# Ones matmuls, a reordered first key block, and an earlier gate fold in a gated cross-attention kernel

**Trace summary.** The page is one execution under the profiler, slowest core; times in us unless marked ns, Lnnn a source line. Parts: engine busy times, 40 slices in busy tenths (PEclk is TensorE's granted clock), DMA queues, the critical chain, the costliest instruction groups (busy, mean ns, idle before and its releaser), DMA issues.

```text
span 304.0 us, 6136 instructions; the slowest of 8 cores (298.1 to 304.0 us)
## 1 busy us (share of the span) xinstructions
PE 264.6 (87%) x2441; PEld 201.8 (66%) x2441; DVE 258.5 (85%) x425; ACT 210.6 (69%) x202; POOL 211.1 (69%) x163
## 2 busy tenths in 40 slices
PE   0596899999999997877788888888888899899996
PEld 0595688888888884434455555555555698688885
DVE  1969988999899889999899999999899976676641
ACT  3323524444544459999989999999999886866641
POOL 9639576777777559889978888889978964322220
PEclk9999999999999999999799999999799897999999
DMA  6899158544377443688849774444400029993000
GB/s 159 231 381 278 23 125 180 109 106 105 82 150 135 106 99 85 78 144 178 205 88 206 171 183 81 83 82 84 83 0 2 2 65 302 328 344 131 2 2 17
DMA packets 22403, 39.65 MB, mean 130 GB/s; under 512 B 4195, under 2 KB 16886, under 8 KB 21750
## 3 DMA queue, kind: packets, MB, share of 16 engines
q1 hardware_dynamic: 14342, 32.03, 43.4%
q10 hardware_dynamic: 8032, 7.23, 9.9%
HBM read 29.11 MB, written 8.32 MB: 123 GB/s over the span
## 4 chain that ended last, share of the span: by engine, by line
PE 47%; DVE 34%; POOL 7%; ACT 6%; issue 2%; DMA 1%; SPq 1%; DVEq 0%; POOLq 0%; ACTq 0%
DVE s L1142 23%; POOL pT L510 6%; PE pt L776 5%; PE pacc L1004 5%; ACT e L629 3%; PE pk L85 3%; PE pk L86 3%; PE pk L87 3%; PE pv L85 3%; PE pv L86 3%; PE pv L87 3%; PE ps L844 3%; PE pgu L85 2%; PE pgu L87 2%; PE pgu L86 2%; PE pw L872 2%
## 5 line engine op out<-in xcount | busy, mean ns | idle before, releaser
L1142 DVE TENSOR_SCALAR_CACHE_REDUCE s<-ps 128x1024 f32<-128x1024 f32 (+2 forms) x112 | 117.3, 1107 | 2.6 <-PE ps L844 2.1
L510 POOL TENSOR_SCALAR pT<-words 128x2048 bf16<-128x2048 uint8 (+1 forms) x56 | 87.3, 1577 | 8.6 <-ACT words L636 4.3
L629 ACT ACTIVATE e<-s,bias,sq 128x6404 uint8<-128x6404 f32 x15 | 86.0, 5730 | 1.6 <-POOL bias L479 0.8
L844 PE MATMUL ps<-kT,qT 128*128 128x512 bf16 (+2 forms) x208 | 63.4, 384 | 16.7 <-DVE s L1142 11.6
L557 ACT ACTIVATE vT<-pv,bv 128x512 f32<-128x512 f32 (+1 forms) x25 | 15.7, 677 | 42.8 <-PE pv L87 42.8
L449 POOL TENSOR_TENSOR kr<-kq 128x1024 f32<-128x1024 f32 (+1 forms) x13 | 24.3, 1873 | 27.3 <-DVE kq L1093 27.2
L844 PEld LDWEIGHTS ps<-kT,qT 128*128 128x128 bf16 x208 | 13.8, 99 | 39.1 <-DVE s L1142 32.1
L85 PE MATMUL pk<-wkv_hi,ctx_hi 128*128 128x256 f32 x94 | 30.8, 327 | 3.3 <-DVE kint L1086 3.3
L889 PEld LDWEIGHTS po<-v,pT 128*128 128x128 bf16 (+1 forms) x832 | 26.6, 96 | 9.7 <-POOL pT L510 6.3
L872 PEld LDWEIGHTS pw<-ident,e 128*128 128x128 f32 x184 | 24.3, 150 | 11.1 <-issue 2.8
L872 PE MATMUL pw<-ident,e 128*128 128x128 f32 x184 | 30.0, 289 | 1.0 <-DVE s L1142 0.6
(11 more groups left out here) (199 smaller groups left out, 617.6 us busy)
## 6 DMA issues: line engine op xcount, KB each, us to landing
w<-in_experts SPq DMA_DIRECT2D x16, 768.0 KB, 10.8
kT<-kT_parts SPq DMA_DIRECT2D x13, 600.4 KB, 6.6
vT<-in_ctx SPq DMA_DIRECT2D x11, 512.0 KB, 10.7
kT_parts<-turned ACTq DMA_DIRECT2D x11, 384.0 KB, 6.9
kT_parts<-turned ACTq DMA_DIRECT2D x11, 240.0 KB, 4.9
kT<-turned SPq DMA_DIRECT2D x36, 48.0 KB, 4.5
wkv<-in_Wkv SPq DMA_DIRECT2D x2, 256.0 KB, 5.1
vT<-in_ctx SPq DMA_DIRECT2D x2, 256.0 KB, 4.7
```

The lines of the kernel that those rows point to most:

```text
L510: nc.gpsimd.tensor_scalar(*unpacking(u % 2, g), 1.0, 0.0, ALU.mult, ALU.add).then_inc(unpacked, 1)
L629: nc.scalar.activation(e8[:, u % 2, :], s[:, u % 2, :], ACT.Exp, bias=bias[:, u % 2:u % 2 + 1], scale=sq[:, u:u + 1], accum_out=sums[:, u: ...
L844: mm = nc.tensor.matmul(ps[:, piece_buffer(u, c), b - a:b - a + m], qT[:, u, :], kT[:, u % NEAR, b:b + m], start=True, stop=True)
L1142: nc.vector.tensor_scalar(s[:, j, a:a + w], ps[:, piece_buffer(u, c), 0:w], 1.0, None, ALU.mult, ALU.max, accum_out=smax[:, j, c:c + 1]).t ...
```

**Timings so far.**

| what | us |
|---|---|
| median of 3 runs (304.75 to 305.01) | 304.76 |
| the profiled execution, its own time | 305.85 |
| its span on the slowest core, 7 | 304.0 |
| spans of all cores | 298.1 to 304.0 |
| PE busy, of the span | 264.6 (87%) |
| DVE busy | 258.5 (85%) |
| ACT busy | 210.6 (69%) |
| POOL busy | 211.1 (69%) |

**Task.**

```python
k, v = split(ctx @ Wkv + bkv)            # 6,404 context rows, 16 heads of 16
q = layernorm(x) @ Wq + bq
q, k, v = int8_fake_quant(q, k, v)       # q, k by row and head, v by column
attn = uint8_fake_quant(softmax(q @ k.T / 4))
x = x + tanh(g_xattn) * ((attn @ v) @ Wp + bp)
x = x + tanh(g_ffn) * moe(layernorm(x))  # 64 experts, top 8, one shared expert
```

**Patch.** TensorE runs 40 and then 30 matmuls of ones into an unread bank ahead of the first block. The bias load, the identity and x move from SyncE's queue to ScalarE's; the bias is split on GpSimd in rows 0, 32 and 64; the first block's four tiles go in order, with a semaphore after the second, and VectorE quantises them in two halves. The norm of x comes ahead of the quantising, and its square root's table is loaded at the start. The clearing of kT is divided between GpSimd and VectorE. In heads 0 to 3 each score piece but the first has 4, 4, 4 or 2 ones matmuls ahead of it, written to the piece's own buffer, which the scores then overwrite. Ones also go before the turns of head 14 and between the last weighings. The fold of the gate and the scaling of Wp leave GpSimd's loop over heads 8 and 9 for places before the heads.

```diff
+FILL = [4, 4, 4, 2] + [0] * (H - 4)
 # SyncE
-sp.dma_start(bk, io["bkv"][:, 0:D].broadcast_to([PARTS, D])).then_inc(bk_in, 16)
-sp.dma_start(ident[:, :], io["eye"]).then_inc(bk_in, 16)
-sp.dma_start(x[:, :], io["x"]).then_inc(x_in, 16)
 # GpSimd
+pool.tensor_scalar(bk3[0:1, :], hi[0:1, :], 1.0, 0.0, ALU.mult, ALU.add).then_inc(bk3_ready, 1)
+for at in (slice(32, 64), low):
+    pool.tensor_tensor(bkr[at, :], bk[at, :], hi[at, :], ALU.subtract).then_inc(bsteps, 1)
+pool.wait_ge(bsteps, 2)
+pool.tensor_scalar(bk3[32:33, :], mid[32:33, :], 1.0, 0.0, ALU.mult, ALU.add).then_inc(bk3_ready, 1)
+pool.tensor_tensor(bk3[low, :], bkr[low, :], mid[low, :], ALU.subtract).then_inc(bk3_ready, 1)
-pool.memset(kT[:, 0:2, :]...)
 split_low(0)
-pool.memset(kT[:, 2, :].bitcast(U32), 0).then_inc(made, 1)
+pool.memset(kT[:, 0, :].bitcast(U32), 0).then_inc(made, 1)
 split_low(1)
 split_low(2)
+pool.memset(kT[:, 1, :].bitcast(U32), 0).then_inc(made, 1)
...
+if c == NC - 1:
+    pool.tensor_scalar(bp[:, :], bp[:, :], tgates[:, 0:1], 0.0, ALU.mult, ALU.add).then_inc(xb_ready, 1)
+    pool.tensor_tensor(bp[:, :], bp[:, :], x[:, :], ALU.add).then_inc(xb_ready, 1)
 split_keys(c)
...
 if n in (0, 3):
+    pool.tensor_scalar(wps[:, k, :], wp[:, k, :], sv[:, k:k + 1], 0.0, ALU.mult, ALU.add).then_inc(wps_ready, 1)
     make_bias(k)
-if u == SPARE:
-    fold_gate()
-if u == SPARE + 1:
-    scale_wp()
 # ScalarE
+act.dma_start(bk, io["bkv"][:, 0:D].broadcast_to([BKROWS, D])).then_inc(bk_in, 16)
+act.dma_start(ident[:, :], io["eye"]).then_inc(ident_in, 16)
+nc.scalar.activation(ln2[:, 1:2], ones[:, 0:1], ACT.Sqrt)
 nc.scalar.copy(wkv_hi[:, :, 0:D], wkv[:, :, 0:D]).then_inc(w_hi, 1)
+act.dma_start(x[:, :], io["x"]).then_inc(x_in, 16)
 split_high(0)
+act.wait_ge(qsteps, VAR1)
+nc.scalar.activation(ln[:, 1:2], ln[:, 0:1], ACT.Sqrt).then_inc(root, 1)
 split_high(1)
 # TensorE
+stay_awake(40, pq[:, 0:P])
 pe.wait_ge(w_lo, 1)
+stay_awake(30, pq[:, 0:P])
 project_k(0)
...
+for _ in range(FILL[u] if c else 0):
+    nc.tensor.matmul(ps[:, piece_buffer(u, c), 0:P], ones[:, :], ones[:, :], start=True, stop=True)
...
 for g in range(WG):
+    stay_awake(4, spare)
     turn_packed(H - 2, g)
...
 weigh(u, n)
+if u == H - 2 or n == 0:
+    stay_awake(5, spare)
 # VectorE
+nc.vector.memset(kT[:, 2, :].bitcast(U32), 0).then_inc(made_dve, 1)
 weights_low(0)
 split_low(0)
-q.then(nc.vector.tensor_tensor(bkr, bk, hi, ALU.subtract))
...
+normalise_x()
+finish_h()
+split_low(1)
+dve.wait_ge(k_half, 1)
+quantise_first(0).then_inc(ksteps, 1)
+weights_low(1)
+dve.wait_ge(k_ready, 1)
+quantise_first(1).then_inc(k_taken, 1)
+split_low(2)
```

More of the change, by code:

```diff
@@ L34 @@
 PARTS = 3
+BKROWS = 32 * (PARTS - 1) + 1
 QR = PARTS * HD
@@ L55 @@
 BEFORE = 4
-SPARE = 8
 SETS = 9
@@ L63 @@
 QMIN = 1e-8
-VAR1, VAR2 = 7, 6
+VAR1, VAR2 = 3, 6
 def last_axis(ap, n):
@@ L203, in program @@
             pre[n] for n in ("turned", "h", "hT", "wq", "bq", "qf", "qint", "qturn", "qscale", "qinv"))
-        early = turned[0:PARTS, 1].rearrange("p a b n -> p (a b n)").bitcast(F32)
-        bk, bkr, bkl = (early[:, n * D:(n + 1) * D] for n in range(3))
+        early = turned[0:BKROWS, 1].rearrange("p a b n -> p (a b n)").bitcast(F32)
+        bk, bkr = (early[:, n * D:(n + 1) * D] for n in range(2))
         ctx_hi, ctx_lo, kq, kr1 = (pre[n] for n in ("ctx_hi", "ctx_lo", "kq", "kr1"))
@@ L237, in program @@
         first_in, hi_first, lo_first = sem("first_in"), sem("hi_first"), sem("lo_first")
-        made = sem("made")
+        made, made_dve, ident_in, bsteps, k_half = (sem(n) for n in ("made", "made_dve", "ident_in", "bsteps", "k_half"))
         identb_ready, bk3_ready = sem("identb_ready"), sem("bk3_ready")
@@ L361, in near @@
                     sp.wait_ge(made, 6)
+                    sp.wait_ge(made_dve, 1)
                 sp.wait_ge(turned_taken, c + 1)
@@ L431, in _ @@
             pool.memset(bk3[:, :].bitcast(U32), 0).then_inc(made, 1)
+            pool.wait_ge(bk_in, 16)
+            pool.wait_ge(made, 2)
+            hi, mid = (t.bitcast(BF16)[:, 1::2] for t in (bk, bkr))
+            lower, low = slice(32, BKROWS), slice(64, BKROWS)
+            pool.tensor_scalar(bk3[0:1, :], hi[0:1, :], 1.0, 0.0, ALU.mult, ALU.add).then_inc(bk3_ready, 1)
[4 more added lines that the diff above has]
+            pool.tensor_tensor(bk3[low, :], bkr[low, :], mid[low, :], ALU.subtract).then_inc(bk3_ready, 1)
+            pool.wait_ge(bk3_ready, PARTS)
             pool.memset(qT[:, :, :].rearrange("p a n -> p (a n)").bitcast(U32), 0).then_inc(made, 1)
-            pool.memset(kT[:, 0:2, :].rearrange("p a n -> p (a n)").bitcast(U32), 0).then_inc(made, 1)
             pool.memset(q0[:, :].bitcast(U32), 0).then_inc(made, 1)
@@ L465, in _ @@
                     split_low(3)
+                if c == NC - 1:
+                    pool.wait_ge(ffn_in, 16 * 5)
+                    pool.wait_ge(tanhs, 1)
+                    pool.tensor_scalar(bp[:, :], bp[:, :], tgates[:, 0:1], 0.0, ALU.mult, ALU.add).then_inc(xb_ready, 1)
+                    pool.wait_ge(xb_ready, 1)
+                    pool.wait_ge(x_in, 16)
+                    pool.tensor_tensor(bp[:, :], bp[:, :], x[:, :], ALU.add).then_inc(xb_ready, 1)
                 split_keys(c)
@@ L482, in _ @@
                 if n in (0, 3):
-                    make_bias(n // 3)
+                    k = n // 3
+                    pool.tensor_scalar(wps[:, k, :], wp[:, k, :], sv[:, k:k + 1], 0.0, ALU.mult, ALU.add).then_inc(wps_ready, 1)
+                    make_bias(k)
                 pool.wait_ge(v_kept, n + 1)
@@ L489, in _ @@
                                        1.0, 0.0, ALU.mult, ALU.add).then_inc(v_unpacked, 1)
[L491 to L500, removed]
             for u in range(H - 2):
@@ L567, in take_turned @@
                                pt[:, :, :, :].bitcast(U32)[:, :, :, 0:w]).then_inc(turned_taken, 1)
+            act.dma_start(bk, io["bkv"][:, 0:D].broadcast_to([BKROWS, D])).then_inc(bk_in, 16)
+            act.dma_start(ident[:, :], io["eye"]).then_inc(ident_in, 16)
+            act.wait_ge(made, 1)
+            nc.scalar.activation(ln2[:, 1:2], ones[:, 0:1], ACT.Sqrt)
             act.wait_ge(wk_in, 16)
             nc.scalar.copy(wkv_hi[:, :, 0:D], wkv[:, :, 0:D]).then_inc(w_hi, 1)
+            act.dma_start(x[:, :], io["x"]).then_inc(x_in, 16)
             act.wait_ge(first_in, 16)
@@ L579, in _ @@
             nc.scalar.copy(kq[:, 0], kint[:, :, :]).then_inc(k_first, 1)
-            act.wait_ge(qsteps, VAR1)
-            nc.scalar.activation(ln[:, 1:2], ln[:, 0:1], ACT.Sqrt).then_inc(root, 1)
             act.wait_ge(bv_in, 16)
@@ L596, in _ @@
                                    pq[:, 0:P].bitcast(BF16)).then_inc(q_taken, 1)
-                    act.wait_ge(made, 5)
+                    act.wait_ge(made, 4)
                     nc.scalar.copy(q0[0:HD, :], pq[0:HD, 0:KC // 8].bitcast(BF16)).then_inc(q_taken, 1)
@@ L736, in project_k @@
                 if c == 0:
[L737 to L745, removed]
+                    for i in range(tiles(0)):
+                        if i == 2:
+                            pe.wait_ge(lo0_ready, 1)
+                            pe.wait_ge(lo1_ready, 1)
                         keys(i)
+                        if i == 0:
+                            pe.wait_ge(bk3_ready, PARTS)
                         mm = add_bias(i)
+                        if i == 1:
+                            mm.then_inc(k_half, 1)
                 else:
@@ L778, in turn_keys, with stay_awake @@
                 mm.then_inc(turned_ready, 1)
+            def stay_awake(n, out=pgu[:, 3, 0:P]):
+                for _ in range(n):
+                    nc.tensor.matmul(out, ones[:, :], ones[:, :], start=True, stop=True)
+            pe.wait_ge(made, 1)
+            stay_awake(40, pq[:, 0:P])
             pe.wait_ge(w_lo, 1)
+            stay_awake(30, pq[:, 0:P])
             project_k(0)
@@ L786, in _ @@
                 if c == 2:
-                    pe.wait_ge(bk_in, 32)
+                    pe.wait_ge(ident_in, 16)
                     pe.wait_ge(h_ready, 1)
@@ L918, in _ @@
                         weigh(u - LAG_PV, c - WG + 1)
-            def stay_awake(n, out=pgu[:, 3, 0:P]):
-                for _ in range(n):
-                    nc.tensor.matmul(out, ones[:, :], ones[:, :], start=True, stop=True)
             pe.wait_ge(copied, NSC * H)
+            spare = ps[:, 0, 0:P]
             for g in range(WG):
+                stay_awake(4, spare)
                 turn_packed(H - 2, g)
-            spare = ps[:, 0, 0:P]
             stay_awake(8, spare)
@@ L1039, in _ @@
             split_low(0)
-            dve.wait_ge(bk_in, 32)
-            hi, mid = (t.bitcast(BF16)[:, 1::2] for t in (bk, bkr))
-            unit = [ident[0:PARTS, n:n + 1] for n in range(PARTS)]
-            q.then(nc.vector.tensor_tensor(bkr, bk, hi, ALU.subtract))
[L1045 to L1054, removed]
             def normalise_x():
@@ L1074, in quantise @@
```

(29 more changed lines are left out.)

**Estimate beforehand.** It took TensorE, fully busy from 44 to 106 us, to carry any earlier delay to the end one for one. Savings of 6 + 1.2 + 0.8 = 8 us gave 296.8 us, between 293.5 and 301.0.

**After the run.** The kernel now needs 1.1% more time.

The changed kernel takes 308.24 us (median of 4 runs, 307.69 to 308.93) beside 304.75 us of the kernel before: 1.0114 times its time, 95% interval 1.0099 to 1.0130. It is 3.5 us slower, where 8 us faster had been forecast. The profiled execution took 308.93 us; its slowest core, core 3, has a span of 307.1 us. Beside it stands core 7 of the kernel before, its slowest.

A forecast was written before the change was run, and what follows sets the result against it.

The forecast's parts named there:

- The first block would end about 6 us earlier: First key block on TensorE: 28 matmuls at 0.117 us take 3.3 us instead of 9.5, about 6 us at most.
- The normalisation of x moves into VectorE's early idle time and gives some of that back: Second key block, which cannot move as far: moving the norm from between two VectorE blocks recovers some; no separate size.
- The fold of the gate 1.2 us: Gate folding leaves the chain at 206 us for GpSimd's idle time before the heads; its two steps save 1.2 us.
- the ones in heads 0 to 3 0.8 us: Ones matmuls in the early heads, aimed at a 7 us stretch at clock 0.76; counted as 0.8 us saved.
- The ones in the last weighings cost what they give: Ones between the last weighings: taken as nil, since what the clock gives back they cost.
- The way in which it would end slower: Ones fall in the scores' TensorE-VectorE loop, 28 pieces paying some 0.1 us; first block awaits loads: about 306 us; slower 0.04.

**Why the prediction was wrong.**

The main cause of the slower time is one VectorE operation in the first key block. GpSimd clears the second row of kT (2.77 us) just as VectorE scales the first half block, and that scaling takes 3.24 us instead of 0.18 on all eight cores. With this clearing alone moved to ScalarE the kernel took 304.30 us instead of 308.24, level with the 304.97 of the kernel before beside it. From the first block's first reduction to the second block's VectorE takes 8.2 us, against 4.7 before and 5.5 to 6.1 with the clearing on ScalarE. The second part is the norm of x, put ahead of the first block: VectorE and ScalarE, each in program order, wait for a load that lands 5.9 to 9.9 us after its issue. VectorE's wait is 1.2 to 5.7 us by core. With x loaded first the kernel took 306.66 us; with x first and the clearing on ScalarE together 303.54.

Point by point:

- *The first block would end about 6 us earlier, as its 28 matmuls run at 0.117 us and no longer wait for the bias.* The mechanism held for TensorE: the first block ran from 8.7 to 12.3 us on the slowest core, 5 us sooner than before, and the bias was ready. The step that failed is the one behind it, that VectorE would take the block when TensorE has it. Its first reduction started at 19.07 us instead of 17.35 on the slowest core (14.8 to 19.1 us over the cores, against 15.9 to 17.8), and the chain reached the scores 6.25 us later. Without the 70 ones ahead of the block its first matmuls took 0.21 us each, the block ended 2.3 us later, and the kernel took 309.22 us, which is 1.0116 of its kernel before against 1.0114 with them. So the rate came as forecast, and its place on the path did not.
- *The normalisation of x moves into VectorE's early idle time and gives some of that back.* This step failed too, and by the runs its sign was wrong, though none moved the norm alone. The idle time was there, but x was not: nothing in the forecast asked when x lands. In the kernel before its load took 6.4 us from issue on the slowest core and was not waited for, as VectorE was busy until 20.57 us.

  And where the norm had stood, little was won: from the second block's first reduction to the third's VectorE took 10.4 us before and takes 9.8 to 10.9 now, as it waits 1.7 to 2.9 us for the third block's keys, which TensorE makes with a granted clock of 0.53 to 0.70. With the second row's clearing on ScalarE the clock stayed at 1.00 there on two cores, and on them the stretch took 7.7 and 7.8 us.

  With the norm put back behind the first block, and both clearings away from VectorE's work, the first reduction started at 12.07 to 14.16 us and the kernel took 301.54 us, 0.9868 (0.9826 to 0.9910) of the kernel before; no core waited for the third block's keys then, though the clock there was 0.55 to 0.76, since VectorE had the norm to do. Not all of this gain is the early part: on the slowest cores the scores are reached 0.44 us sooner than before, and the heads and the tail are 1.95 and 1.44 us shorter.
- *The clearing of kT.* It was not in the sum at all. The kernel before had a trace of it: a 2.76 us clearing from 8.80 us on, beside which a VectorE operation on 3 rows, started at 9.62, took 2.08 us. The Trainium skill, "SBUF — State Buffer", section "Who interferes with whom", says that VectorE's `tensor_scalar` in its two-port mode and a GpSimd instruction exclude each other from a shared pair of ports for a whole instruction, while `tensor_reduce` is not concerned. The trace agrees: the scaling ends 0.03 us after the clearing on the slowest core, and the reduction ahead of it takes 0.68 us beside GpSimd's split of the context as without it. Beside the clearing itself a reduction stood on one core of the run without the ones ahead of the block: it took 2.18 us, but 0.13 us behind the start of a cast that took 2.31 instead of 0.22, so that no run shows a reduction alone beside it.
- *The fold of the gate 1.2 us, the ones in heads 0 to 3 0.8 us.* Between the slowest cores of the two traces the heads are 1.97 us shorter, which is the sum forecast; but the split was wrong, and the agreement is luck. On a core of the kernel before whose clock never fell the heads take 110.76 us with the fold still in them, against 110.66 in the changed kernel: there the fold's two steps were worth 0.1 us and not 1.2. The rest is seen only on cores whose clock fell, which on the slowest core before was 0.76 from 148 to 155 us and 0.89 from 215 to 231; whether the fold had a part in the second drop was not tried.
- *The ones in the last weighings cost what they give.* The tail, from the start of the last head's score copies to the last operation, takes 68.7 to 68.9 us by core with them. Before, it took 67.6 us on five cores and 70.1 or 70.2 on three, whose clock fell there: a cost of 1.1 to 1.4 us on the five and a saving of 1.2 to 1.5 on the three. With the whole later half of the change alone, the ones in heads and tail and the earlier fold and scaling, the kernel took 304.60 us, 0.9990 (0.9969 to 1.0010) of the kernel before. So of the 2 us of heads and fold at most 0.9 reached the time. Why not more is not settled; in that run the tail of the slowest core still lasted 69.67 us.
- *The way in which it would end slower*, the scores' loop paying for the ones, did not happen: with them the heads last 110.7 us on all eight cores. (It counted 28 pieces; 24 have ones ahead of them.)

Left open: 1.2 of the 3.9 us that moving the second row's clearing gave, and how much of the last 2.8 us, from 304.30 with that clearing on ScalarE to 301.54 with the norm put back as well, is the norm's place and how much the first row's clearing, which moved with it.

**What to carry to other kernels.**

Work moved into an engine's idle time is free only if its inputs are there: look up the landing of its load, and ask what stands behind it in that engine's program order. The stretch that it leaves gets shorter only if the next input of that engine comes sooner too. Before a long GpSimd clearing is moved, see which VectorE operations it will then lie beside. Judge a faster block by when its reader comes to it, not by its own rate.

**What was not expected of the hardware.**

A VectorE operation on 128x32 values took 3.24 or 3.25 us beside a GpSimd clearing of 2.77 us, against 0.18 us alone, on all eight cores. VectorE's operations on one column did not suffer beside the other clearing: on core 2 of the changed kernel one took 0.15 us at 11.44 us, in the middle of a clearing from 10.09 to 12.86.

The load of x, 128 KB, moved to a queue with two smaller loads ahead of it, did not land sooner after its issue: 9.9 us on the slowest core, 6.4 before, and 5.9 to 9.9 against 5.4 to 7.8 over the cores. The Trainium skill, "DMA: Bandwidth & Descriptors", section "Issuing engines are not separate DMA queues", says that loads of all issuing engines interleave on the same DMA engines. The trace fits this, with those engines busy for 0.87 to 0.95 of the time from 7.9 to 18.4 us on the slowest core; what the load stood behind it does not show.

TensorE's clock, 1.00 in the first block on the slowest core, was 0.50 from 19.2 to 23.0 us, after 6.9 us without a matmul, and 0.55 from 31.8 to 37.4 us, after another wait of 3.9 us. So the warm start was lost again before the second block.
